# A three-layer decoder on one core: the self-attention loop issues a step further ahead, its last steps open cross-attention, and the start-up loads are cut differently

## The diff under test

- The first 512 columns of the transposed input are loaded in two transfers of 256 columns (one pair of tiles each) with a semaphore each, instead of one.
- ScalarE runs one Identity activation on a constant before it waits for any input.
- The first queries' matmuls write bank 5 in place of bank 2, and wait for no eviction.
- In the self-attention loop all projections move one step earlier (keys five steps ahead, queries and values four). On TensorE the scores of tile i+2 move from the end of step i to right behind its probabilities times values. On VectorE the residual and statistics of the tile before move to the start of the step, and the bias of tile i+2 follows the context.
- The work of the two steps in front of cross-attention is put into the loop's last three steps: x1 of tiles 0 and 1 is transposed in step 13, and the scores of tile 0 and their softmax fall in steps 14 to 16, in banks 2 and 3 alone. The first half of the scores of tile 1 comes right after the loop, and the cross-attention loop starts at step 0 (`tiles(..., 0, 2)`).

```diff
-            columns_in(0)
+            for p in range(2):
+                pair = slice(p * PAIR, (p + 1) * PAIR)
+                sp.dma_start(xT_sb[:, :, pair], xT[:, :, pair]).then_inc(l_pair[p], 16)
...
-                    a.activation(qdiag[:, p % 2, 0, h, :], ps[:, 2, 0:PAIR], ACT.Identity,
+                    a.activation(qdiag[:, p % 2, 0, h, :], ps[:, 2 if p else 5, 0:PAIR], ACT.Identity,
...
+            def cross_exp(i, r, c):
+                sc.wait_ge(xs_sub, i * KC + c + 1)
+                a.activation(xprob[:, r, c, :], xprob[:, r, c, :], ACT.Exp, scale=XD ** -0.5).then_inc(xs_exp, 1)
...
+                if i == NT - 3:
+                    for j in range(2):
+                        sc.wait_ge(x1_t, j + 1)
+                        a.activation(x1T[:, j, :, :].rearrange("p c t -> p (c t)"), ps[:, 2 + j, 0:D], ACT.Copy).then_inc(x1_ev, 1)
+                if i >= NT - 1:
+                    cross_exp(0, 0, i - (NT - 1))
+                if there(i, 5) and i % 2:
+                    keys_in((i + 5) // 2)
                 if there(i, 4) and i % 2 == 0:
-                    keys_in((i + 4) // 2)
-                if there(i, 3) and i % 2:
-                    queries_in((i + 3) // 2)
-                if there(i, 3):
-                    v_in(i + 3)
-
+                    queries_in((i + 4) // 2)
+                if there(i, 4):
+                    v_in(i + 4)
+            sc.wait_ge(const, 1)
+            a.activation(first[:], ones[:, 0:1], ACT.Identity)
             sc.wait_ge(l_bqk, 32)
             sc.wait_ge(heads, 1)
             sc.wait_ge(vinit, 3)
             sc.wait_ge(dinit, 3)
-            for i in range(-4, NT + 1):
+            for i in range(-5, NT + 1):
...
-            tiles(sc, cross_step, 2, 2)
+            tiles(sc, cross_step, 0, 2)
...
-                if p % 2 == 0:
+                if p < 2:
+                    pe.wait_ge(l_pair[p], 16)
...
-                pe.wait_ge(qk_ev, EV * p + EV_K)
-                chunk(wq_sb, 0, p, 2, 0).then_inc(qk_mm, 1)
+                if p:
+                    pe.wait_ge(qk_ev, EV * p + EV_K)
+                chunk(wq_sb, 0, p, 2 if p else 5, 0).then_inc(qk_mm, 1)
...
-                        last = mm(ps[t, 2 * c + g, :], x1T[half, r, c, t], xkeys[r][half, c, :, t],
+                        last = mm(ps[t, (2 * c if i else 2) + g, :], x1T[half, r, c, t], xkeys[r][half, c, :, t],
...
+            def self_step(i, r):
+                if there(i):
+                    pe.wait_ge(masked, i + 1)
+                    pe.wait_ge(v_ev, 2 * i + 2)
+                    wait(pe, ctx_n, i - 1)
+                    for h in range(H):
+                        last = mm(ps[(h % 2) * S:(h % 2 + 1) * S, 4 + r, (h // 2) * 34:(h // 2 + 1) * 34],
+                                  prob[:, r, h * S:(h + 1) * S],
+                                  v_sb[:, i % VR, h, :, :],
+                                  start=True, stop=True)
+                    last.then_inc(pv_mm, 1)
+                if there(i, 2):
+                    scores_of(i + 2)
+                if i == NT - 3:
+                    pe.wait_ge(x1_done, 2)
+                    pe.wait_ge(qk_ev, EV * NT // 2)
+                    pe.wait_ge(qk_dve, NT // 2)
+                    pe.wait_ge(v_ev, 2 * NT)
+                    for j in range(2):
+                        for c in range(KC):
+                            last = pe.transpose(ps[:, 2 + j, c * P:(c + 1) * P], x_sb[:, j, c * P:(c + 1) * P], ident[:])
+                        last.then_inc(x1_t, 1)
+                if i == NT - 2:
+                    pe.wait_ge(x1_ev, 2)
+                    scores(0, 0, 0)
+                if i == NT - 1:
+                    scores(0, 0, 1)
+                if there(i, 5) and i % 2:
+                    keys_of((i + 5) // 2)
+                if there(i, 4) and i % 2 == 0:
+                    queries_of((i + 4) // 2)
+                if i == 0:
+                    pe.wait_ge(const, 3)
+                if there(i):
+                    pe.wait_ge(ctx_n, i + 1)
+                    wait(pe, ctx_ev, i)
+                    for b in range(2):
+                        last = pe.transpose(ps[:, 6, b * P:(b + 1) * P], ctxn[:, r, b * P:(b + 1) * P], ident[:])
+                    last.then_inc(ctx_t, 1)
+                if there(i, 4):
+                    values_of(i + 4)
+                if i == -1:
+                    pe.wait_ge(l_wo, 48)
+                    for q2 in range(2):
+                        last = mm(ps[:, 7, 0:D], bv_sb[:, q2:q2 + 1].to_broadcast([P, P]), wo_sb[:, q2, :],
+                                  start=(q2 == 0), stop=(q2 == 1))
+                    last.then_inc(bo_mm, 1)
+                if there(i):
+                    pe.wait_ge(ctx_ev, i + 1)
+                    wait(pe, o_res, i)
+                    if i == 0:
+                        pe.wait_ge(relc, 1)
+                    for q2 in range(2):
+                        last = mm(ps[:, 7, 0:D], ctxnT[:, r, q2 * P:(q2 + 1) * P], wo_sb[:, q2, :],
+                                  start=(q2 == 0), stop=(q2 == 1))
+                    last.then_inc(o_mm, 1)
+            for i in range(-5, NT):
+                self_step(i, i % 2)
+            pe.wait_ge(biased, NT)
+            scores(1, 1, 0)
+            pe.wait_ge(ctx_n, NT)
+            pe.wait_ge(xinit, 6)
+            pe.wait_ge(l_late, 64)
...
-            tiles(pe, cross_step, 2, 2)
+            tiles(pe, cross_step, 0, 2)
...
+                bank = 2 * c if i else 2
...
             def self_step(i, r):
-                if there(i, 1):
-                    j, q = i + 1, 1 - r
-                    ve.wait_ge(sc_mm, j + 1)
-                    wait(ve, pv_mm, j - 1)
-                    v.tensor_tensor(prob[:, q, :].rearrange("p (c g n) -> p g c n", c=KC, g=2),
-                                    ps[:, 0:2, :].rearrange("p g (c n) -> p g c n", c=KC),
-                                    bias[:].rearrange("p (c g h) s -> p g c (h s)", c=KC, g=2), ALU.add).then_inc(biased, 1)
-                if there(i, 2) and i % 2 == 0:
-                    p = (i + 2) // 2
-                    ve.wait_ge(v_ev, 2 * (2 * p + 1))
-                    wait(ve, sc_mm, 2 * (p - 1))
-                    v.scalar_tensor_tensor(qdiag[:, p % 2, 1, :, :], ps[:, 3, PAIR:2 * PAIR].unsqueeze(1).to_broadcast([P, QH, PAIR]),
-                                           bq_sb[:, 1:2], head[:].unsqueeze(2).to_broadcast([P, QH, PAIR]),
-                                           ALU.add, ALU.mult).then_inc(qk_dve, 1)
-                if i == -1:
-                    ve.wait_ge(bo_mm, 1)
-                    v.tensor_tensor(bo_sb[:], bo_sb[:], ps[:, 4, 0:D], ALU.add).then_inc(relc, 1)
-                    ve.wait_ge(relc, 1)
-                    with_bias(0)
+                if there(i, -1):
+                    j = i - 1
+                    ve.wait_ge(o_mm, j + 1)
+                    ve.wait_ge(relc, 2 + j // GROUP)
+                    v.tensor_tensor(res[:, 0, :], ps[:, 7, 0:D], x_sb[:, j, 0:D], ALU.add).then_inc(o_res, 1)
+                    ve.wait_ge(o_res, j + 1)
+                    v.bn_stats(lstats[:], res[:, 0, :]).then_inc(ln_part, 1)
+                    ve.wait_ge(ln_part, j + 1)
+                    v.bn_aggr(lmv[:], lstats[:]).then_inc(ln_stat, 1)
                 if there(i):
                     ve.wait_ge(pv_mm, i + 1)
                     wait(ve, ctx_t, i - 1)
...
                     ve.wait_ge(ctx_rec, i + 1)
                     v.tensor_tensor(ctxn[:, r, :].rearrange("p (b j e) -> p j b e", b=2, j=8), cp[:, :, :, 0:HD],
                                     crec[:, r, :, :].unsqueeze(3).to_broadcast([P, 8, 2, HD]), ALU.mult).then_inc(ctx_n, 1)
+                if there(i, 2):
+                    j, q = i + 2, r
+                    ve.wait_ge(sc_mm, j + 1)
+                    wait(ve, pv_mm, j - 1)
+                    v.tensor_tensor(prob[:, q, :].rearrange("p (c g n) -> p g c n", c=KC, g=2),
+                                    ps[:, 0:2, :].rearrange("p g (c n) -> p g c n", c=KC),
+                                    bias[:].rearrange("p (c g h) s -> p g c (h s)", c=KC, g=2), ALU.add).then_inc(biased, 1)
+                if there(i, 3) and i % 2:
+                    p = (i + 3) // 2
+                    ve.wait_ge(v_ev, 2 * (2 * p + 1))
+                    wait(ve, sc_mm, 2 * (p - 1))
+                    v.scalar_tensor_tensor(qdiag[:, p % 2, 1, :, :], ps[:, 3, PAIR:2 * PAIR].unsqueeze(1).to_broadcast([P, QH, PAIR]),
+                                           bq_sb[:, 1:2], head[:].unsqueeze(2).to_broadcast([P, QH, PAIR]),
+                                           ALU.add, ALU.mult).then_inc(qk_dve, 1)
                 if there(i, 1):
                     j, q = i + 1, 1 - r
                     ve.wait_ge(exped, j + 1)
                     pv = prob[:, q, :].rearrange("p (h s) -> p h s", h=H)
```

(53 more changed lines are left out.)

## What the kernel has to compute

```python
x = layernorm(x + self_attention(x))       # 16 heads of 16, ALiBi bias, 30*tanh(s/30), causal softmax
x = layernorm(x + cross_attention(x, ctx)) # 32 query heads, 8 key/value heads of width 8, no projections
x = layernorm(x + moe(x))                  # 64 experts of 176, top 6 by softmax, plus a shared expert of 352

scores = (q @ k.T + slope * (t - s)) / sqrt(16)
scores = where(causal, 30 * tanh(scores / 30), -inf)
x1 = layernorm(x + softmax(scores) @ v @ Wo.T + bo)
probs2 = softmax(x1_heads @ ctx_heads.T / sqrt(8))
x2 = layernorm(x1 + probs2 @ ctx_heads)
```

## The kernel as it stood

| what | value |
|---|---|
| median of 3 runs | 757.01 us (756.37 to 758.55) |
| profiled execution | 754.79 us, its span 753.0 us |
| TensorE busy | 679.8 us (90%) |
| VectorE busy | 505.9 us (67%) |
| GpSimd busy | 389.7 us (52%) |
| ScalarE busy | 286.2 us (38%) |
| granted TensorE clock, mean | 0.962 of full speed |

### Its profile

How to read it: one execution, slowest core, us unless ns; L and a number is a source line. 1 busy time by engine, 2 the same in 40 slices (tenths; PEclk the granted TensorE clock), 3 DMA queues, 4 the chain that set the end, 5 groups by cost and what they waited for, 6 DMA issues and landing times.

```text
span 753.0 us, 17627 instructions
## 1 busy us (share of the span) xinstructions
PE 679.8 (90%) x4632; PEld 460.6 (61%) x4633; DVE 505.9 (67%) x1647; ACT 286.2 (38%) x597; POOL 389.7 (52%) x510
## 2 busy tenths in 40 slices
PE   5899986788999999887999999999999999999764
PEld 3666664365657667554666766666666666666421
DVE  5688785599888888646566666666666666666426
ACT  2666762355565674630222222222222222222103
POOL 5144433126777766773466655665566555555220
PEclk9999997798899999999999999999999999999888
DMA  8633330125462622233598888888888899987874
GB/s 237 188 121 119 120 119 1 32 90 185 150 208 77 215 79 99 83 118 117 135 218 195 204 207 218 197 219 205 204 220 201 213 196 207 197 205 129 244 202 162
DMA packets 96715, 123.02 MB, mean 163 GB/s; under 512 B 11040, under 2 KB 76800, under 8 KB 96512
## 3 DMA queue, kind: packets, MB, share of 16 engines
q1 hardware_dynamic: 38608, 56.76, 22.5%
q0 software_dynamic: 23616, 30.69, 22.0%
q10 hardware_dynamic: 34416, 34.66, 17.0%
HBM read 71.33 MB, written 50.73 MB: 162 GB/s over the span
## 4 chain that ended last, share of the span: by engine, by line
PE 73%; DVE 11%; issue 5%; DMA 4%; ACT 3%; SPq 2%; DVEq 1%; POOL 0%; POOLq 0%; ACTq 0%
PE ps L969 20%; PE ps L988 14%; PE ps L979 6%; PE ps L845 4%; PE ps L814 4%; PE ps L959 4%; PE ps L834 3%; PE ps L854 3%; PE ps L823 3%; PE ps L698 3%; PE ps L786 2%; PE ps L729 2%; DMA reg_v<-acc_d 2%; DMA acc_d<-reg_q,toks 1%; PE ps L746 1%
## 5 line engine op out<-in xcount | busy, mean ns | idle before, releaser
L504 POOL DMA_INDIRECT acc_d<-reg_q,toks x132 | 207.8, 1574 | 165.9 <-DVE reg_q L1323 146.5
L969 PE MATMUL ps<-wring,reg_q 128*128 x528 | 179.5, 463 | 1.7 <-DVE reg_q L1293 1.7
L988 PE MATMUL ps<-wring,reg_q 88*128 x528 | 136.8, 381 | 0.6 <-ACT reg_q L663 0.6
L988 PEld LDWEIGHTS ps<-wring,reg_q 88*128 88x128 f32 x528 | 99.9, 190 | 37.0 <-issue 5.1
L483 POOL DMA_INDIRECT rows_d<-x_sb,slot x96 | 93.6, 975 | 38.2 <-issue 27.3
L969 PEld LDWEIGHTS ps<-wring,reg_q 128*128 128x128 f32 x528 | 90.8, 192 | 30.1 <-issue 2.4
L663 ACT ACTIVATE reg_q<-ps 88x256 f32<-88x256 f32 x132 | 50.2, 380 | 135.1 <-PE ps L979 115.1
L667 ACT ACTIVATE reg_q<-ps 128x176 f32<-128x176 f32 x132 | 41.9, 318 | 139.6 <-PE ps L969 139.6
L1293 DVE COPY reg_q<-ps 128x256 f32<-128x256 f32 x132 | 56.1, 425 | 49.8 <-PE ps L959 44.1
L1323 DVE TENSOR_SCALAR reg_q<-ps,wcol 128x256 f32<-128x256 f32 x132 | 63.9, 484 | 32.5 <-PE ps L988 32.2
L1303 DVE TENSOR_TENSOR reg_q<-reg_q,ps 128x176 f32<-128x176 f32 x132 | 44.7, 338 | 48.8 <-ACT reg_q L667 48.3
(11 more groups left out here) (201 smaller groups left out, 1039.4 us busy)
## 6 DMA issues: line engine op xcount, KB each, us to landing
wring<-in_wgu SPq DMA_DIRECT2D x64, 352.0 KB
reg_q<-rows_d ACTq DMA_DIRECT2D x134, 136.0 KB, 3.2
wring<-in_wdn SPq DMA_DIRECT2D x64, 176.0 KB
rows_d<-pad ACTq DMA_DIRECT2D x4, 2176.0 KB, 8.9
acc_d<-pad ACTq DMA_DIRECT2D x4, 1664.0 KB, 8.9
reg_qk<-in_ctxT SPq DMA_DIRECT2D x256, 8.0 KB
reg_qk<-acc_d SPq DMA_DIRECT2D x8, 512.0 KB, 8.6
acc_d<-reg_q,toks POOLq DMA_INDIRECT x132, 4.7
```

The source lines that it names most:

```text
L504: g.indirect_dma_start(out=acc_d[:, :], out_offset=bass.IndirectOffsetOnAxis(ap=toks[:, q:q + 1], axis=0), in_=y_sb[:, q, :], in_offset=No ...
L969: last = mm(ps[:, 2 + r, 0:2 * F], xgT[:, r, c * P:(c + 1) * P], wring[:, bass.ds(w_slot * W_SLOT + c * 2 * F, 2 * F)], start=(c == 0), st ...
L988: last = mm(ps[:, 6 + r, 0:D], actT[0:FH, r, c * P:(c + 1) * P], wring[0:FH, bass.ds(slots[0] * W_SLOT + WGU + c * D, D)], start=(c == 0), ...
```

## Measured

Run time went down by 0.7%.

The changed kernel took 750.92 us (median of 12 runs, 746.58 to 754.68) against 756.92 us for the kernel before on the same chip (12 runs). The ratio is 0.993 (95% interval 0.9901 to 0.9959): about 5 us less, where 18.5 were forecast. The profiled execution of the changed kernel took 753.65 us with a span of 751.9 us.

What follows compares the result with a forecast made beforehand. Bounds: a chain of single work at the seam, the start before the matmuls, and TensorE's waits in steady steps. Savings 15 + 3 + 2 = 20 us from 757.0, less 1.5 for VectorE's new order: 738.5 us, range 732 to 746.

Steps and rivals of the forecast that it cites:

- The term for the seam: From self-attention's last output projection to cross-attention's first finished tile: some 11 us in place of 27.5, saving 15 us after growth of the last steps.
- about 11 us afterwards: Expected time from the last projection to the first finished cross-attention tile, about one steady step and a little, instead of 27.5 us.
- The last steps grow by perhaps 1.5 us.: Last self-attention steps: the cross-attention softmax put into them was to lengthen them by perhaps 1.5 us.
- The start, 3 us: Start-up: halved first column transfer, table load and part of the queries' eviction wait off the chain; matmuls at 12.45 some 3 us earlier.
- The steady steps, 2 us: Self-attention's steady steps: scores placed ahead fill part of TensorE's 9.6 us wait for the normalized context, saving 2 us.
- It reaches the end.: After the seam: nothing later is tied to an absolute time, so the seam's 15 us reach the kernel's end.
- The price named for the other side: VectorE in self-attention: residual ahead of context and bias could lengthen each of 15 steps by 1.5 us, giving 759 us.

## Looking back

### Why the prediction was wrong in its size

The forecast was 738.5 us (732 to 746), 18.5 less than before; measured were about 5 us less (ratio 0.993, 0.9901 to 0.9959). The side was right, the size was not.

**The main cause.** The term for the seam, the passage from self-attention into cross-attention, failed: 15 of the 20 us that the forecast added up. By the trace the first tile of cross-attention was finished (its reciprocal started) at 143.5 us in place of 150.7, 7.2 us earlier where the forecast's sum, start and steady steps included, had 20. Two steps of that term were wrong: its size, taken from the wrong tile, and its price, a wait that the forecast left out. The first made the forecast too high, the second lost the changed kernel time that it could have had. VectorE works in program order, and the change put the cross-attention softmax behind the normalization of x1, which waits for GpSimd's inverse root. So VectorE idled 2.29, 2.47 and 3.08 us in the last steps while ready scores lay behind that wait. With only this softmax moved ahead of the wait, the first tile was finished at 133.2 us and the kernel took 742.4 us (four runs; ratio to the kernel before 0.9848, 0.9753 to 0.9942). The 10.3 us at the first tile show the cause; some 1.7 of them went by way of TensorE's clock, half in the changed kernel's last scores and products ahead of that tile and full with the softmax moved (an estimate from their lengths, 3.88 and 2.20 us). The interval of the ratio still overlaps the changed kernel's. That VectorE's queue is strict first in, first out is what the Trainium skill states too ("PSUM — Partial Sum Buffer", section "Engine vs sequencer instructions"); the timeline agrees, with the 2.29 us idle.

So the parts of the change don't add up at the first tile. With the new start and the new order but the old seam, it is finished at 143.3 us, and with the new seam alone, in the old order, at 147.8 (ratio 0.9925, 0.9878 to 0.9972), both earlier than the 150.7 before. With the new seam on top of the new start and order it is 143.5: the seam brought nothing more up to there, or 1.5 us if a stretch at half clock ahead of all moved work, which the execution with the old seam doesn't have, is set aside. The ratios of the times (0.9956 with the old seam, 0.993 with the new) are too close to show this; the traces do, one of each kernel.

**The size of the seam was misread.** The forecast took 27.5 us from the end of the last output projection (131.4) to the first finished tile, and put that tile at the chain's first `xrec` row, 158.90 us. The chain shows only work that something later waited for. The reciprocal of the first tile ran at 150.7 us and isn't on the chain; 158.90 is the second tile. The seam was thus some 19 us, and "about 11 us afterwards" could save only some 8, not 16.5. Of the 12.8 us that are missing at the first tile (20 less 7.2) this is the largest part, 8.3 (27.5 less 19.2). The seam afterwards, 12.4 us in place of 11, makes 1.4, and the end of the loop, 0.4 us earlier in place of 3.5 (3 and 2 less 1.5), makes 3.1.

**"The last steps grow by perhaps 1.5 us."** They grew by 4.3 us from the residual of tile 13 to that of tile 15 (15.0 us, against 10.7 with the seam put back). With the softmax ahead of the wait they took 10.2 us, no longer than without it. The forecast put only a small price on the softmax and did not ask what lay in front of it in VectorE's queue.

That the kernel with the softmax moved lies inside the forecast range is partly luck. Its seam fell to 7.1 us (133.2 less 126.1), which is 12.1 less than the true 19.2 where the forecast had 16.5, and its loop ended 5.4 us earlier than before where the forecast had 3.5.

**The start, 3 us.** TensorE's first matmul came 0.9 us earlier (5.50 us against 6.40), the first queries' matmuls 3.4 (9.05 against 12.45) and VectorE's first bias 3.6 (17.9 against 21.5), so the mechanism was right. By the first residual 0.9 were left: with the new order 14.4 us lie between first bias and first residual, against 11.7 before (14.3 with the new order alone). With the start alone the same stretch took 14.8 us, 8 of them at a granted clock of 0.57, and the kernel took 0.9975 (0.9925 to 1.0024) of the time before.

**The steady steps, 2 us.** This was too little. With start and order new and the seam old, the loop from first to last residual took 92.8 us in place of 98.3, 5.5 less; 2.1 of them lie in the last two steps, where the forecast saw nothing left to gain (10.7 us in place of 12.8 from the residual of tile 13 to that of tile 15). In the changed kernel TensorE's wait for the normalized context fell from 9.6 to 1.6 us. This term, the smallest of the forecast, is the largest that the traces show up to the last residual.

**"It reaches the end."** Only partly. The 7.2 us at the first finished tile of the changed kernel were 4.8 at the first scatter of tokens to the experts and 5.2 at the last. Between the first and the second tile the changed kernel took 10.6 us, the kernel before 8.2. TensorE had just idled 3.67 us for the transposed x1, which ScalarE copies behind an exponential that needed the late softmax, and went on at half clock. Of the changed kernel, the wait, and the stretches (length; busy us of PE, PEld, DVE, ACT and POOL; granted clock, DMA share, GB/s):

```profile
139.63 1.98 PE L775 MATMUL ps<-reg_qk,x1T 64*64 64x512 f32 x8 [3.67 <-ACT x1T L625]
```

```profile
135.00:140.00 5.00, 1.33 (x13) 1.06 (x15) 4.65 (x5) 1.79 (x3) 0.16 (x1) 0.88 0.08 22
140.00:145.00 5.00, 5.00 (x48) 3.36 (x40) 1.97 (x5) 1.51 (x2) 0.00 (x0) 0.50 0.73 243
145.00:150.00 5.00, 5.00 (x47) 3.08 (x46) 4.90 (x6) 2.34 (x3) 2.21 (x8) 0.50 0.36 117
150.00:155.00 5.00, 5.00 (x57) 3.40 (x56) 1.37 (x5) 2.48 (x4) 0.00 (x0) 0.75 0.06 17
```

TensorE is busy for 1.33 of 5 us, and then has 1.2 GHz for the next 10: eight score matmuls take 1.98 us where they take 1.09 at 155.57. In the experts, which weren't changed, this execution then lost 4.1 us more against the kernel before (411.2 us from the last scatter to the end, against 407.1), with a granted clock of 0.66 from 350 to 360 us where the kernel before had 1.00.

The price named for the other side, 1.5 us more in every step because the residual goes first on VectorE, did not come: the steps became shorter. What came true of it is narrower: the wait for the root stands in the same step as the residual, and costs where a softmax follows it.

Left open is how much of the last few microseconds is the change. With the order alone the kernel took 1.0045 (1.0006 to 1.0083) of the time before, though its first tile was finished 4.5 us earlier; that gain was gone by the last scatter, behind 25 us (160 to 185) with a granted clock of 0.71 where the kernel before had 0.98. Whether the order makes such a fall of the clock more likely is not shown.

### What to carry to other kernels

When work is moved into an engine's idle time, look at which wait of that engine's own program makes the idle time, and put the moved work ahead of that wait; behind it the idle time stays and the work comes on top. Before sizing a gap from the chain of waits, take the first and last start of the line in question: the first row of a repeated instruction on the chain need not be its first execution. And size two edits that meet in one stretch together: by the traces each gained alone here, and up to the first finished tile the second added next to nothing to the first.

### What the runs showed of the hardware

Runs of one program differ by about 1%, and the longer ones tend to be those with a lower mean granted clock: the changed kernel took 746.82 us in a run with 0.971 and 754.68 us in one with 0.957. The order isn't strict: another run took 752.31 us with 0.953. A gain of under 1% is of the size of this spread. A fall of the clock can differ between executions of the same steps: behind the same wait of TensorE for expanded queries, 2.25 us between 100 and 103 us, the granted clock from 100 to 105 us was 0.66 in the changed kernel and 0.74 with the new order alone, and 1.00 with the seam put back and with the softmax moved.

GpSimd's small steps of the inverse root get longer when VectorE applies the mask, an operation with both inputs in SBUF. Of the changed kernel, GpSimd's timeline and then VectorE's:

```profile
112.81 0.27 POOL L109 TENSOR_SCALAR lrs<-ltmp,lrs 128x1 f32<-128x1 f32 x1
...
113.61 1.10 POOL L109 TENSOR_SCALAR lrs<-ltmp,lrs 128x1 f32<-128x1 f32 x1
...
117.82 1.30 POOL L108 TENSOR_SCALAR ltmp<-lrs,ltmp 128x1 f32<-128x1 f32 x1
```

```profile
112.23 1.22 DVE L1133 TENSOR_TENSOR prob<-ps,bias 128x1024 f32<-128x1024 f32 x1
113.36 1.22 DVE L1147 TENSOR_TENSOR prob<-prob,mask 128x1024 f32<-128x1024 f32 x1
...
117.69 1.22 DVE L1147 TENSOR_TENSOR prob<-prob,mask 128x1024 f32<-128x1024 f32 x1
```

The step of L109 takes 0.27 us beside the bias addition, which reads PSUM, and 1.10 us beside the mask, and ends just after it (114.71 and 114.58). The Trainium skill states this ("SBUF — State Buffer", section "SBUF: two separate sides"): a pair of ports is shared by VectorE and GpSimd, and whichever starts first, of a VectorE operation with two SBUF inputs and a GpSimd operation that reads SBUF, holds it for its whole length. These rows agree. The new order puts the mask beside the root, where the old one had the bias addition: in the kernel before no step of the roots from 101 to 136 us took more than 0.34 us. Of the three waits for the root in the last steps only the first, of 2.29 us, met a mask: its step at 117.82 us took 1.30 us, where the same step took 0.34 beside no mask.
